# Fused layer-1 front: x quantized one sequence ahead, a rounding pass moved to ScalarE, gate tiles in a new order

### Which function is being tuned?

```python
# layer 1; 16 heads of 8; E - DR = 0, so the unrotated parts of q and k are empty
xn   = layernorm(x)
q, k = gelu(rope(xn @ wqr + bqr)), gelu(rope(xn @ wkr + bkr))
v    = gelu(xn @ wkv + bkv) @ wv + bv                     # latent, 32 wide
attn = causal_softmax(q @ k.T / sqrt(8)) @ v @ wo + bo

def fp4(x):                                               # blocks of 16 along the last dimension
    scale = max(max(abs(xb)) / 6, 1e-12)
    return GRID[searchsorted(MID, abs(xb / scale))] * sign(xb) * scale
                                                          # GRID = 0 .5 1 1.5 2 3 4 6
def fp4_linear(x, w): return fp4(x) @ fp4(w).T
ffn  = fp4_linear(silu(fp4_linear(xn, w_gate)) * fp4_linear(xn, w_up), w_down)   # inner width 352
x    = x + attn + ffn
```

### Which lines change?

- The pass max(power, 1) x ROUND over `xp` and over `hp` leaves VectorE. ScalarE makes relu(ROUND x power - ROUND) instead (`steps_x`, `steps_h`), and VectorE's add and subtract passes become `scalar_tensor_tensor` instructions that put ROUND back in.
- `quantize_x` runs one sequence further ahead: the quantization of sequence n+2 stands between the gated products of sequence n+1; it is split into `quantize_x` and `round_x`, with ScalarE's pass between them. GpSimd's scaling of it goes to the end of GpSimd's turn.
- The gate tiles of a sequence stand further apart in TensorE's order, and the transposes and down projections of the sequence behind lie between them; `scale_h` opens VectorE's turn, and `subtract_h` comes before the third product.
- The copy of v out of PSUM goes from ScalarE to VectorE.
- `qp` and `kp` get two buffers in layer 1's front (those of layer 0's front, now shared), with a semaphore for even and one for odd sequences.
- Neither front waits for its last stores at its end: SP waits for them in the attention, ahead of the quad that reads them. Layer 0's front loads two quads ahead in place of four, and the other two are loaded at the start of the attention.

The diff, without arguments that are only handed on, and with context cut:

```diff
@@ -187,11 +191,16 @@
     return 0 if n == 0 else (n - 1) // 2 * STORED
+def stored_base(n):
+    return stored_count(NB + stored_by(n)) if n > 0 else STORED
 GROUPS = ((0, 2), (2, 6), (6, 8))
 def layer0_front(nc, sem, a, x, ones, ident, tri, identb, amask, kh, rowb, colb, w0, w1, nlater, gpos, wy, wsc,
-                 v_all, later, q_img, k_img, qm, qk_in, half, rot, wkv, bkv, wv):
+                 v_all, later, q_img, k_img, qm, qk_in, half, rot, wkv, bkv, wv, qp, kp, q_stored, k_stored):
     DH = D // 2
@@ -260,15 +267,12 @@
                         sp.wait_ge(q_stored[2], STORED)
-                        for m in range(PRELOADED):
+                        for m in range(FIRST):
                             load_quad(sp, m, q_img, k_img, qm, kh, qk_in)
 ...
                 sp.wait_ge(s["late_in"], 96)
-                for e in range(2):
-                    sp.wait_ge(q_stored[e], stored_count(NB - 2 + e) + STORED)
-                    sp.wait_ge(k_stored[e], stored_count(NB - 2 + e) + STORED)
             @blk.tensor
@@ -789,7 +793,7 @@
 def attention(nc, sem, layer, x, qm, kh, ident, identb, amask, wo, gpos, nlater, v_all, later, q_img, k_img, ones, qk_in, rowb, s,
-              half, stats, out):
+              half, stats, out, late_stores):
     L = f"a{layer}_"
@@ -1198,6 +1202,9 @@
                                      nrows[24 * r:24 * r + 24, :]).then_inc(s["nrows_in"], 16)
+                if layer == 0:
+                    for m in range(FIRST, PRELOADED):
+                        load_quad(sp, m, q_img, k_img, qm, kh, qk_in)
                 place_max(0)
@@ -1205,6 +1212,10 @@
                             sp.wait_ge(s["b_filled"], base["b_filled"] + 5 * (q - 1))
+                        n = q // 4 + 1
+                        if q % 4 == 0 and n >= NB - 2:
+                            for stored_to in late_stores:
+                                sp.wait_ge(stored_to[stored_by(n)], layer * stored_base(n) + stored_count(n) + STORED)
                         load_quad(sp, q + PRELOADED, q_img, k_img, qm, kh, qk_in)
@@ -1246,7 +1257,7 @@
 def layer1_front(nc, sem, a, x, rstd, shift, ident, rowb, colb, w1, wy, v_all, q_img, k_img, qm, kh, qk_in,
-                 rot, wkv, bkv, wv):
+                 rot, wkv, bkv, wv, qp, kp, q_stored, k_stored):
     with ExitStack() as c:
@@ -1262,7 +1273,6 @@
         qrest, krest = sb("qrest", [P, T]), sb("krest", [P, T])
-        qp, kp = sb("qp", [P, 3, T], BF16), sb("kp", [P, 3, T], BF16)
         xy, xp = sb("xy", [P, T]), sb("xp", [P, T])
@@ -1272,25 +1282,22 @@
         names = ("xn_ready xn_read xt_ready l_mm lat_ready v_mm v_ready r_mm rotated q_sum k_sum q_ready k_ready "
-                 "q_round k_round q_rest k_rest q_split k_split q_stored k_stored x_rounded x_quant x_t xqt_ready g_mm "
-                 "silu_ready h_tile h_rounded h_quant h_t ht_ready d_mm x_done dve_step w_t w_copied").split()
+                 "q_round k_round q_rest k_rest q_split k_split x_rounded x_quant x_t xqt_ready g_mm "
+                 "silu_ready h_tile h_power h_steps x_power x_steps h_rounded h_quant h_t ht_ready d_mm x_done dve_step w_t w_copied").split()
         s = {k: sem("f_" + k) for k in names}
 ...
                     if m == NB - 1:
+                        sp.wait_ge(k_stored[2], 2 * STORED)
+                        sp.wait_ge(q_stored[2], 2 * STORED)
                         for i in range(PRELOADED):
 ...
                     sp.wait_ge(s["q_split"], m + 1)
-                    store_q(sp, q_img, m, qp, s["q_stored"])
+                    store_q(sp, q_img, m, qp[:, m % 2, :, :], q_stored[stored_by(m)])
                     sp.wait_ge(s["k_split"], m + 1)
-                    store_k(sp, k_img, m, kp, s["k_stored"])
-                    if m < NB - 1:
-                        sp.wait_ge(s["q_stored"], (m + 1) * STORED)
-                        sp.wait_ge(s["k_stored"], (m + 1) * STORED)
-                sp.wait_ge(s["q_stored"], NB * STORED)
-                sp.wait_ge(s["k_stored"], NB * STORED)
+                    store_k(sp, k_img, m, kp[:, m % 2, :, :], k_stored[stored_by(m)])
             @blk.tensor
@@ -1366,25 +1373,29 @@
                         rotated_part(n + 1, 1)
+                        transpose_xq(n + 1)
                     if behind:
                         transpose_h(n - 1, 0)
+                    if ahead:
+                        gate_up(n + 1, 0)
+                    if behind:
                         transpose_h(n - 1, 1)
                         down(n - 1, 0)
+                        transpose_h(n - 1, 2)
+                        down(n - 1, 1)
                     if ahead:
-                        transpose_xq(n + 1)
                         rotated_part(n + 1, 2)
                         rotated_part(n + 1, 3)
-                        gate_up(n + 1, 0)
+                        gate_up(n + 1, 1)
                     if behind:
-                        transpose_h(n - 1, 2)
-                        down(n - 1, 1)
                         transpose_h(n - 1, 3)
                         down(n - 1, 2)
+                    if ahead:
+                        values(n + 1)
+                        gate_up(n + 1, 2)
+                    if behind:
                         down(n - 1, 3)
                     if ahead:
-                        gate_up(n + 1, 1)
-                        values(n + 1)
-                        gate_up(n + 1, 2)
                         if n + 2 < NB:
@@ -1426,13 +1437,13 @@
                     act.wait_ge(s["q_ready"], m + 1)
-                    if m > 0:
-                        act.wait_ge(s["q_stored"], m * STORED)
-                    nc.scalar.activation(qp[:, 0, :], qf[:, :], ACT.Identity).then_inc(s["q_round"], 1)
+                    if m >= 2:
+                        act.wait_ge(q_stored[stored_by(m - 2)], stored_base(m - 2) + stored_count(m - 2) + STORED)
+                    nc.scalar.activation(qp[:, m % 2, 0, :], qf[:, :], ACT.Identity).then_inc(s["q_round"], 1)
                 def round_q_rest(m):
                     act.wait_ge(s["q_rest"], m + 1)
-                    nc.scalar.activation(qp[:, 1, :], qrest[:, :], ACT.Identity).then_inc(s["q_round"], 1)
+                    nc.scalar.activation(qp[:, m % 2, 1, :], qrest[:, :], ACT.Identity).then_inc(s["q_round"], 1)
                 def gelu_k(m):
@@ -1442,13 +1453,21 @@
                     act.wait_ge(s["k_ready"], m + 1)
-                    if m > 0:
-                        act.wait_ge(s["k_stored"], m * STORED)
-                    nc.scalar.activation(kp[:, 0, :], kf[:, :], ACT.Identity).then_inc(s["k_round"], 1)
+                    if m >= 2:
+                        act.wait_ge(k_stored[stored_by(m - 2)], stored_base(m - 2) + stored_count(m - 2) + STORED)
+                    nc.scalar.activation(kp[:, m % 2, 0, :], kf[:, :], ACT.Identity).then_inc(s["k_round"], 1)
                 def round_k_rest(m):
                     act.wait_ge(s["k_rest"], m + 1)
-                    nc.scalar.activation(kp[:, 1, :], krest[:, :], ACT.Identity).then_inc(s["k_round"], 1)
+                    nc.scalar.activation(kp[:, m % 2, 1, :], krest[:, :], ACT.Identity).then_inc(s["k_round"], 1)
+                def steps_x(m):
+                    act.wait_ge(s["x_power"], m + 1)
+                    nc.scalar.activation(xp[:, :], xp[:, :], ACT.Relu, bias=colb[:, 10:11], scale=ROUND).then_inc(s["x_steps"], 1)
+                def steps_h(m):
+                    act.wait_ge(s["h_power"], m + 1)
+                    nc.scalar.activation(hp[:, :], hp[:, :], ACT.Relu, bias=colb[:, 10:11], scale=ROUND).then_inc(s["h_steps"], 1)
                 def silu(m, t):
@@ -1456,10 +1475,6 @@
                     nc.scalar.activation(act_g[:, t % 2, :], ps_g[:, 0:INNER], ACT.Silu).then_inc(s["silu_ready"], 1)
-                def copy_values(m):
-                    act.wait_ge(s["v_mm"], m + 1)
-                    nc.scalar.activation(v_all[:, m, :], ps_lv[:, :], ACT.Identity).then_inc(s["v_ready"], 1)
                 def copy_h(m, t):
@@ -1471,6 +1486,7 @@
                 copy_xt(0)
+                steps_x(0)
                 act.wait_ge(s["w_t"], 1)
@@ -1482,31 +1498,37 @@
                         gelu_k(n)
+                        round_q(n)
+                        round_k(n)
                     if ahead:
                         gelu_latent(n + 1)
-                    if here:
-                        round_q(n)
-                        round_k(n)
+                        copy_xqt(n + 1)
                     if behind:
                         copy_h(n - 1, 0)
-                        copy_h(n - 1, 1)
                     if ahead:
-                        copy_xqt(n + 1)
                         silu(n + 1, 0)
                     if here:
+                        steps_h(n)
+                    if behind:
+                        copy_h(n - 1, 1)
+                    if here:
                         round_q_rest(n)
```

(101 more changed lines are left out.)

### What did one profiled run look like?

The page is one execution under the profiler, slowest core; times in us unless marked ns, Lnnn a source line. Parts: engine busy times, 40 slices in busy tenths (PEclk is TensorE's granted clock), DMA queues, the critical chain, the costliest instruction groups (busy, mean ns, idle before and its releaser), DMA issues. The chain is left out here.

```text
span 873.7 us, 23179 instructions
## 1 busy us (share of the span) xinstructions
PE 713.4 (82%) x9365; PEld 371.7 (43%) x9365; DVE 691.1 (79%) x1006; ACT 538.6 (62%) x822; POOL 432.1 (49%) x947
## 2 busy tenths in 40 slices
PE   3798617999999999967877777775699999999997
PEld 2565402444444444433344444444244444444443
DVE  5579728989888998755898888965888888888881
ACT  2677404777777777855564545541377777777775
POOL 2146534667666756622443444432256555655662
PEclk9999955999999999978798989877589999999998
DMA  7034460122222222000221201241022212222210
GB/s 218 37 109 145 169 193 24 55 58 59 58 58 58 58 59 57 4 1 1 72 73 72 73 13 61 73 145 72 21 58 59 70 44 66 70 70 58 70 34 26
DMA packets 62650, 59.48 MB, mean 68 GB/s; under 512 B 10160, under 2 KB 57808, under 8 KB 62544
## 3 DMA queue, kind: packets, MB, share of 16 engines
q1 hardware_dynamic: 61680, 56.95, 20.8%
q10 hardware_dynamic: 864, 1.05, 0.4%
HBM read 29.92 MB, written 27.26 MB: 65 GB/s over the span
## 5 line engine op out<-in xcount | busy, mean ns | idle before, releaser
L978 DVE TENSOR_REDUCE a_nmax<-a_ring 128x2 f32<-128x1024 f32 (+3 forms) x448 | 393.9, 913 | 44.7 <-PE a_ring L861 37.8
L1064 ACT ACTIVATE a_probs<-a_ring 128x1024 f32<-128x1024 f32 x320 | 325.6, 1021 | 104.2 <-PE a_ring L878 101.7
L1154 POOL TENSOR_SCALAR_AFFINE_SELECT a_probs<-a_probs 128x256 f32<-128x256 f32 (+1 forms) x448 | 190.4, 439 | 152.7 <-ACT a_probs L1064 152.0
L894 PE MATMUL a_ps_o<-a_probs,a_vh 128*25 128x256 f32 (+2 forms) x2560 | 189.7, 389 | 0.0
L849 PE MATMUL a_ring<-kh,qm 48*64 48x512 bf16 (+3 forms) x2048 | 135.1, 319 | 40.1 <-PEq L238 16.7
L878 PE MATMUL a_ring<-qm,kh 51*64 51x512 bf16 (+3 forms) x2048 | 135.0, 319 | 7.9 <-DMA qm<-a_nrows 6.3
L878 PEld LDWEIGHTS a_ring<-qm,kh 51*64 51x64 bf16 x2048 | 42.8, 105 | 110.3 <-issue 63.1
L849 PEld LDWEIGHTS a_ring<-kh,qm 48*64 48x64 bf16 x2048 | 53.1, 109 | 79.2 <-ACT a_probs L1064 30.6
L861 PE MATMUL a_ring<-amask,identb 64*64 64x128 bf16 (+2 forms) x1280 | 86.2, 239 | 0.0
L894 PEld LDWEIGHTS a_ps_o<-a_probs,a_vh 128*25 128x25 f32 x2560 | 53.9, 103 | 59.1 <-POOL a_probs L1154 17.1
L1458 ACT ACTIVATE f_act_g<-f_ps_g 128x352 f32<-128x352 f32 x32 | 14.8, 463 | 61.3 <-PE f_ps_u L1338 61.3
(11 more groups left out here) (233 smaller groups left out, 1163.8 us busy)
## 6 DMA issues: line engine op xcount, KB each, us to landing
kh<-k_img SPq DMA_DIRECT2D x128, 96.0 KB, 2.2
qm<-q_img SPq DMA_DIRECT2D x128, 96.0 KB, 2.2
k_img<-c_kp SPq DMA_DIRECT2D x8, 384.0 KB, 2.4
q_img<-c_qp SPq DMA_DIRECT2D x8, 384.0 KB, 3.3
q_img<-f_qp SPq DMA_DIRECT2D x8, 384.0 KB, 2.6
k_img<-f_kp SPq DMA_DIRECT2D x8, 384.0 KB, 3.1
x<-in_x SPq DMA_DIRECT2D x8, 256.0 KB, 7.4
k_img<-c_kp SPq DMA_DIRECT2D x8, 256.0 KB, 2.7
```

The costliest lines, as they stand in the source:

```text
L894: last = nc.tensor.matmul(ps_o[32 * k:32 * k + OW + VW, c0:c1], vh[:, j, 8 * (m // 2 % 2) + 2 * k + m % 2, :], probs[:, m % 2, v, r, c0 + ...
L978: nc.vector.tensor_reduce(out, ins, AX.X, ALU.max, negate=True).then_inc(s["a_reduced"], 1)
L1064: nc.scalar.activation(probs[:, m % 2, v, :, :].rearrange("p r t -> p (r t)"), ring[:, SLOT["b", g], :, :].rearrange("p r t -> p (r t)"), ...
L1154: nc.gpsimd.affine_select(diagonal, diagonal, [[0, diagonal.shape[1]], [1, P]], ALU.is_ge, 0.0, base=0, channel_multiplier=-1).then_inc(s[ ...
```

### How fast was the old version?

| | us |
|---|---|
| time before, median of 3 runs | 875.32 (873.12 to 875.49) |
| the profiled execution's own time | 875.39 |
| its span in the profile | 873.7 |
| busy: PE, DVE, ACT, POOL | 713.4, 691.1, 538.6, 432.1 |
| granted TensorE clock, mean share of full speed | 0.91 |

### What happened to the run time?

Change in run time: -0.96%.

The changed kernel takes 865.83 us (863.17 to 867.29, 6 runs), the kernel before 873.95 us in the same 6 rounds: a ratio of 0.9904, 95% interval 0.9887 to 0.9922. That is 8.1 us less. The profiled execution has a span of 863.3 us (873.7 before).

What follows compares the result with a forecast made beforehand. Layer 1's front was taken as bound by a ring of in-order engines, with no engine full. 875.3 us less 4 (periods), 4 (tail), 2 (store wait) and some 2 (TensorE's gaps) gave about 863 us, range 847 to 874.

Steps and rivals of the forecast that it cites:

- shorter periods in layer 1's front: Layer 1's front: seven periods between its eight sequences get shorter, 2 to 5 us in all, entered as 4 us.
- its tail: End of layer 1's front, last sequence: less waiting and less VectorE work, 3 to 4 us, entered as 4 us.
- the end of layer 0's front: Hand-over from layer 0's front to its attention: the wait for the last stores goes, about 2 us.
- shorter gaps of TensorE: TensorE's idle gaps get shorter, bringing some 2 us more.
- the ring of gate tile, SiLU, product, GELU and rounding: Layer 1's front: chain of in-order engines setting the period, 23.4 to 23.8 us in the new order against about 24.1.
- the stretch from product 1 to the end of gate tile 3: Part of layer 1's ring: 8 to 9 us of VectorE, with the quantization of x inside it.
- 1.5 us less work a sequence: VectorE in layer 1's front: loses passes of 1.73 us (hp) and 0.43 (xp), gains the copy of v (about 0.6).
- The wait and the work on krest ahead of the last sequence's scaling: Layer 1's tail: the last sequence no longer waits 2.38 us and works 1.23 us on krest before its scaling.
- 0.89 us on hp replaced by a pass of ScalarE: Layer 1's tail: VectorE's 0.89 us on hp gives way to a ScalarE pass under other work.
- The way to the slow side: Layer 1's ring through the new ScalarE passes is a microsecond longer, eight times, eating the tail's gain: 879 us; slower 0.11.

Runs made afterwards that it cites:

- Layer 1's front alone: Changed kernel with layer 0's boundary put back (four quads loaded ahead, front waits for its last stores), beside the kernel before: 871.43 us, ratio 0.9978.

### Why was the prediction right in its range, and wrong in most of its terms?

**The time and the sign were right, and two wrong terms made up for each other.** 863 us was forecast, with 847 to 874 as the range; 865.83 us was measured, against 873.95 before. The sum had 4 us for shorter periods in layer 1's front, 4 for its tail, 2 for the end of layer 0's front and 2 for shorter gaps of TensorE. The end of layer 0's front gave 5.5 us and the settled periods next to nothing, so that the total came out near the forecast by luck.

**The main cause of the gain is the end of layer 0's front.** With the new boundary there and layer 1's front as before, the kernel took 868.49 us beside 874.06: 5.5 of the 8.1 us. The prediction gave that boundary 2 us, because it saw only the wait for the landing of the last stores. It did not follow SP, which issued sixteen DMAs of loads (eight pairs of about 0.9 us) before the last stores of q. With eight of them moved into the attention, those stores are issued at 115.15 us instead of 118.74 and the attention begins 5.6 us earlier. With the eight put back and the wait left out, the kernel took 869.79 us, so these loads are worth about 3.6 us and the wait for the landing about 2; the intervals leave this split open by about 2 us. The loads cost nothing where they now stand: from the attention's first reduction to the start of layer 1's front it is 261.2 us in both traces.

**The period was forecast to fall, and did not.** A period is the time from one reduction of h to the next. The prediction walked round the ring of gate tile, SiLU, product, GELU and rounding, and found 23.4 to 23.8 us a sequence against an old period of 24.1, 2 to 5 us less in all. (Its listed terms add up to 21.9 to 22.9 us, and to 22.9 to 23.9 with the last SiLU and product, 0.46 and 0.52 us.) Two things were wrong. The old period was too low: the 24.1 us are a mean over the starts of the quantization of x, whose first distance is 19.3 us (390.76 to 410.04) because the pipeline is filling; the last four of the six periods before the tail take 25.51 us each. And the new ring was too short: the same four periods take 25.33 us in the changed kernel. It did not get longer than the old one either. What the changed kernel loses, 1.8 us from the front's start to the third reduction, it loses while the pipeline fills, and 1.4 us of that are four matmuls of the rotated parts that ran in 3.32 us at a granted clock of 0.55, where later sequences have 1.88.

**The step that failed in the ring is the stretch from product 1 to the end of gate tile 3, put at 8 to 9 us.** It took 11.4 us to the SiLU behind it (product 1 at 496.64 us, SiLU 3 at 508.02); the rest of the ring was shorter than forecast, and VectorE waited 0.92 us before product 1, not about 3. Two things filled that stretch. First, 1.94 us: VectorE's pass over 128x32 elements, 0.18 us when alone, took 2.12, until GpSimd's scaling of h had ended. With that scaling cut to one block the kernel took 852.78 us; with both engines' work untouched and GpSimd's two scalings in the other order it took 855.26 us. Either way the pass is back at 0.18 us, and the settled period at 24.0 and 23.9 us: without the hold the ring is nearly what was forecast. Second, about 1.2 us: TensorE has no instruction for 4.7 us before that gate tile, and runs its two gate and two up matmuls in 1.42 and 1.38 us, where those of tile 2 took 0.86 and 0.75; the windows view gives a granted clock of 0.53 from 505.4 to 507.9 us, which is about the lower level, 1.2 GHz.

**Less work on VectorE was not less time.** The prediction counted 1.5 us less work a sequence. The pass over hp that it counted at 1.73 us takes 0.89 when nothing holds it (both durations are in the kernel before's rows), so the work taken away was 0.89 and 0.43 us less the copy of v (0.68): 0.6 us. And VectorE's busy time rose, from 22.2 to 23.4 us a period, because its passes are held by GpSimd for about 4.5 us of a sequence in the new order and about 2.6 in the old (sums of what each pass takes beyond its own duration: 0.36, 1.94, 0.88, 0.95 and 0.38 us; 0.23, 0.84, 0.64 and 0.87 us). With the constants made on VectorE again the kernel took 867.70 us beside 875.37, a ratio of 0.9913 whose interval (0.9897 to 0.9930) holds the changed kernel's 0.9904. ScalarE's making them is thus no large part of the gain; up to some 3 us stay open.

**The tail had the right size, and half of its mechanism.** 3 to 4 us were forecast; the last two stretches of the front took 40.48 us instead of 44.91, 4.4 us less. The wait and the work on krest ahead of the last sequence's scaling went as foreseen: the seventh period is 2.7 us shorter. The other part, 0.89 us on hp replaced by a pass of ScalarE, gave nothing: from the last reduction of h to the start of GpSimd's last scaling it is 11.15 us, 10.96 before, since ScalarE's pass takes 1.47 us, VectorE waits 0.94 us for it, and its last rounding pass is held (2.46 us for 1.62). The remaining 1.9 us come from the granted clock: the last transposes and down projections took 5.70 us at 1.00 instead of 7.64 at 0.63, after a gap of TensorE of 1.01 us instead of 8.72. That is the term of 2 us for shorter gaps of TensorE, which came true here and at gate tile 3 did not: the gap there became longer, 4.7 us where it had been 1.40.

**How far the single profiles carry.** The start of the front, for which nothing was forecast, was 3.3 us shorter; the first reduction of h no longer stands behind the quantization of the next x. But 1.2 us of that are there with layer 1's front as before too (26.21 us for 27.41, at a granted clock of 0.80 for 0.54 in its first 9.1 us). Layer 1's front alone was worth 1.9 to 2.6 us by its own runs (871.43 us).

**The way to the slow side was not taken.** A ring longer than the old period by a microsecond was named as the strongest rival. The new period is 1.2 us above the 24.1 that the prediction took for the old one, but the old one was 25.5 us itself, and what made the ring longer than forecast was GpSimd's hold and TensorE's gap.

### What carries over to other kernels?

When passes are moved to another place in an engine's order, look at what GpSimd does at that time: a VectorE pass of 0.18 us can take 2.12 us beside it, and the exchange of two GpSimd instructions was worth more here (1.3%) than the whole change (1.0%). Put GpSimd's long passes beside VectorE's reductions and reads of PSUM. Read a block's end from the queue of the engine that issues the DMAs: loads issued ahead of the last store delay the barrier by their issue time, whether or not anybody waits for the data. Take a pipeline's period from its settled part: here a mean over all eight starts gave 24.1 us where the settled period was 25.5.

### What did the runs show of the hardware that was not expected?

In these traces the hold between VectorE and GpSimd goes by who is first, and lasts until the first one ends. In the changed kernel the pass over f_krest begins at 491.67 us, 0.27 us after a GpSimd pass that ends at 492.68, and ends 0.55 us after it; alone it takes 0.68. The other way round, GpSimd's sum into f_kc, which takes 1.27 us at its fastest, takes 2.58 us when a VectorE pass over 1408 columns has begun 0.16 us before it:

```profile
498.40 1.62 DVE L1577 SCALAR_TENSOR_TENSOR f_hy<-f_hy,f_hp 128x1408 f32<-128x1408 f32 x1
498.56 2.58 POOL L1653 TENSOR_TENSOR f_kc<-f_kc,f_ks 128x512 f32<-128x512 f32 x1 [4.32 <-DVE f_ks L1558]
```

Held were VectorE's `tensor_scalar` passes and those with two inputs in SBUF. Not held beside GpSimd's 2.58 us were the reduction (1.61 us) and the sum that reads PSUM (0.68 us).

The Trainium skill, page "SBUF — State Buffer", section "Who interferes with whom", states that a VectorE instruction in a mode with two ports, or with two SBUF inputs beside a GpSimd instruction that reads SBUF, and a GpSimd instruction exclude each other, and that the one that comes second is blocked until the first ends; it names reductions as free of that. This case's traces agree, with 2.12 us in place of 0.18, and 1.61 us for the reduction in either place.
